# Loading a mixture-of-experts layer's weights in eight transfers placed along the attention, in place of one

### What is the reference?

```python
q = _ln(latents, sa_ln_g, sa_ln_b)
x = latents + _mha(q, q, sa_in_w, sa_in_b, sa_out_w, sa_out_b)
qc = _ln(x, ca_q_ln_g, ca_q_ln_b)
kv = _ln(tokens, ca_kv_ln_g, ca_kv_ln_b)
x = x + _mha(qc, kv, ca_in_w, ca_in_b, ca_out_w, ca_out_b)
h = _ln(x, g, b); logits = h @ rw.T + rb
vals, idx = top_k(logits, 2); gates = softmax(vals)
h1 = gelu(einsum('nd,efd->enf', h, fc1_w) + fc1_b)      # e = 8 experts, f = 512
eo = einsum('enf,edf->end', h1, fc2_w) + fc2_b
out = x + sum over the two chosen experts of gate * eo
```

### Which lines change?

`load_fc` becomes eight steps, `load_fc:0` to `load_fc:7`, one for each expert, of 514 KB each. They are issued on ACT's queue as before. In the list the step behind `mT:0` is gone, and the eight stand each behind a `scores` step: behind 21, 14, 26, 46, 62, 52, 51 and 34. The old wait stands only in front of the first. DVE's `stage` waits for all eight. Without the `load_fc` steps the two lists are the same.

```diff
-    neg:0 max:16 warm:2 max:20 warm:3 mT:0 load_fc:0 warm:2 qkl:3 k:1 warm:4 max:21 warm:2 scores:6 max:22 warm:4
+    neg:0 max:16 warm:2 max:20 warm:3 mT:0 warm:2 qkl:3 k:1 warm:4 max:21 warm:2 scores:6 max:22 warm:4 scores:5
...
+    max:24 pv:1 max:41 oc:0 neg:1 scores:22 max:30 mT:1 warm:3 scores:23 max:44 pv:9 max:28 scores:21 load_fc:0
...
                 elif kind == "load_fc":
-                    act.wait_ge(m_filled, M_RING["qk0", 0] + 1)
-                    act.wait_ge(s_filled, max(S_RING["qk0", g] for g in range(1, G)) + 1)
-                    act.dma_start(fc_sb[:, :, :], fc_w).then_inc(fc_loaded, 16)
+                    if n == 0:
+                        act.wait_ge(m_filled, M_RING["qk0", 0] + 1)
+                        act.wait_ge(s_filled, max(S_RING["qk0", g] for g in range(1, G)) + 1)
+                    act.dma_start(fc_sb[:, n], fc_w[:, n]).then_inc(fc_loaded, 16)
...
                 elif kind == "stage":
                     o = ORDER[step]
-                    dve.wait_ge(fc_loaded, 16)
+                    dve.wait_ge(fc_loaded, 16 * E)
```

More of the change, by code:

```diff
@@ L72 @@
     max:5 clear:1 warm:4 max:4 max:0 warm:1 v:0 max:6 clear:2 max:3 warm:3 max:2 warm:4 max:1 v:1 qk0:3 ctx_hat:0
-    neg:0 max:16 warm:2 max:20 warm:3 mT:0 load_fc:0 warm:2 qkl:3 k:1 warm:4 max:21 warm:2 scores:6 max:22 warm:4
-    scores:5 max:19 warm:2 scores:0 warm:1 max:17 warm:1 scores:4 warm:1 max:23 warm:3 scores:7 max:18 fill:0
-    clear:3 warm:2 max:14 ctx_T:0 scores:3 max:12 neg:2 warm:1 pv:3 mT:2 max:8 max:10 max:13 warm:1 q:1 scores:1
-    pv:2 scores:2 max:15 scores:19 warm:1 max:9 warm:3 scores:18 max:11 warm:1 ctx_vA:0 max:31 scores:16 max:27 pv:0
@@ L77 @@
-    scores:17 max:24 pv:1 max:41 oc:0 neg:1 scores:22 max:30 mT:1 warm:3 scores:23 max:44 pv:9 max:28 scores:21
-    max:40 pv:8 scores:20 max:29 pv:11 max:25 scores:11 max:26 pv:10 scores:13 max:46 warm:3 max:45 neg:3 oc:2
-    scores:10 oT:0 scores:12 warm:2 max:43 scores:8 pv:5 max:42 mT:3 scores:9 max:47 pv:6 max:63 scores:14 warm:2
-    max:59 ctx_k:0 scores:15 max:48 pv:4 neg:5 scores:27 max:58 pv:7 max:62 oc:1 scores:30 oT:2 scores:26 warm:2
-    max:57 scores:29 warm:2 mT:5 max:56 warm:2 scores:31 max:60 pv:13 scores:28 max:61 ctx_vB:0 neg:7 scores:24
@@ L82 @@
[L82 to L106, removed]
@@ L107 @@
-    store:3 comb:2 gather:5 comb:4 store:4 comb:7 store:1 gather:6 comb:5-6 store:2 store:5 store:7 store:0 store:6
+    neg:0 max:16 warm:2 max:20 warm:3 mT:0 warm:2 qkl:3 k:1 warm:4 max:21 warm:2 scores:6 max:22 warm:4 scores:5
+    max:19 warm:2 scores:0 warm:1 max:17 warm:1 scores:4 warm:1 max:23 warm:3 scores:7 max:18 fill:0 clear:3 warm:2
+    max:14 ctx_T:0 scores:3 max:12 neg:2 warm:1 pv:3 mT:2 max:8 max:10 max:13 warm:1 q:1 scores:1 pv:2 scores:2
+    max:15 scores:19 warm:1 max:9 warm:3 scores:18 max:11 warm:1 ctx_vA:0 max:31 scores:16 max:27 pv:0 scores:17
@@ new lines @@
+    max:24 pv:1 max:41 oc:0 neg:1 scores:22 max:30 mT:1 warm:3 scores:23 max:44 pv:9 max:28 scores:21 load_fc:0
+    max:40 pv:8 scores:20 max:29 pv:11 max:25 scores:11 max:26 pv:10 scores:13 max:46 warm:3 max:45 neg:3 oc:2
+    scores:10 oT:0 scores:12 warm:2 max:43 scores:8 pv:5 max:42 mT:3 scores:9 max:47 pv:6 max:63 scores:14 load_fc:1
+    warm:2 max:59 ctx_k:0 scores:15 max:48 pv:4 neg:5 scores:27 max:58 pv:7 max:62 oc:1 scores:30 oT:2 scores:26
+    load_fc:2 warm:2 max:57 scores:29 warm:2 mT:5 max:56 warm:2 scores:31 max:60 pv:13 scores:28 max:61 ctx_vB:0
@@ new lines @@
+    neg:7 scores:24 pv:15 scores:25 max:50-51 pv:14 mT:7 max:52 scores:47 pv:12 oc:3 oT:1 scores:46 load_fc:3 max:55
+    scores:44 warm:2 oT:3 scores:40 max:35 warm:1 scores:45 warm:1 osT:0 max:54 warm:1 scores:42 max:49 pv:23
+    scores:58 kc_diag:0 max:53 neg:6 proj:0 scores:41 scores:43 pv:22 mT:6 scores:63 ln:2 max:37 scores:62 load_fc:4
+    pv:20 scores:59 scores:56 pv:21 hat:2 max:38 warm:1 hT:2 max:36 oc:5 scores:57 max:32 q:2 scores:61 pv:29
+    scores:60 max:39 pv:31 max:33 scores:52 load_fc:5 scores:48 pv:28 scores:54 max:34 neg:4 pv:30 oc:7 max:66
@@ new lines @@
+    scores:53 max:67 warm:1 mT:4 max:64 warm:1 scores:49 max:65 oT:5 scores:51 load_fc:6 warm:1 max:70 scores:55
+    pv:26 max:69 scores:50 pv:24 max:68 scores:39 scores:38 pv:27 max:77 scores:32 neg:8 mT:8 pv:25 oc:6 scores:33
+    max:71 scores:37 oT:7 neg:9 pv:19 max:79 scores:36 mT:9 pv:16 scores:34 load_fc:7 max:78 scores:35 pv:18 max:76
+    scores:65 oT:6 pv:17 oc:4 neg:11 mT:11 scores:66 max:74 scores:64 warm:1 oT:4 max:75 warm:1 max:73 max:72 osT:1
+    pv:32 neg:10 proj:1 pv:33 oc:8 scores:69 scores:67 ln:3 oT:8 scores:75 hat:3 scores:68 warm:3 mT:10 scores:73
@@ new lines @@
+    pv:35 hT:3 scores:74 pv:34 oc:9 q:3 scores:71 scores:70 pv:39 pv:38 oT:9 oc:11 scores:72 warm:1 pv:36 oT:11
+    pv:37 max:81 max:83 oc:10 warm:1 oT:10 max:80 max:86-87 warm:3 osT:2 max:82 warm:1 max:85 neg:12 warm:2 proj:2
+    ln:4 max:84 warm:6 mT:12 max:89 max:91 hat:4 warm:2 max:88 neg:13 warm:1 max:90 mT:13 neg:14 warm:4 scores:78
+    hT:4 max:95 warm:2 max:93 split:0 scores:76 warm:1 router:0 scores:77 pv:41 mT:14 scores:81 rank:0 max:94 pv:40
+    oc:12 scores:80 max:92 prefix:0 scores:79 pv:43 scores:84 sel:0 neg:15 warm:1 mT:15 scores:82 pv:42 oc:13 oT:12
@@ new lines @@
+    scores:83 words:0 warm:1 pv:45 pv:44 oc:14 stage:0-1 scores:86-87 gates:0 scores:85 stage:2 xT:0 warm:2 pv:46
+    oT:13 fc1:0 pv:47 fc1:1 oc:15 fc1:2 sel:1 oT:14 stage:3 fc2:0 stage:4 fc2:1 sel:2 xT:1 fc1:3 fc2:2 oT:15 stage:5
+    fc1:4 stage:6 fc2:3 osT:3 fc1:5 stage:7 fc1:6 proj:3 fc2:4 ln:5 stage:8 save:0 fc2:5 stage:9 xT:2 hat:5 sel:3
+    fc1:7 warm:1 fc2:6 save:1 hT:5 stage:10 fc1:8 fc2:7 router:1 fc1:9 save:2 rank:1 fc2:8 xT:3 stage:11-12 fc2:9
+    fc1:10 stage:13 prefix:1 fc1:11-12 fc2:10 fc1:13 stage:14 sel:4 fc1:14 words:1 fc2:11-13 split:1 stage:15 xT:4
@@ new lines @@
+    stage:16-17 fc2:14 fc1:15 save:3 fc1:16-17 gT:0 stage:18 sel:5-6 fc1:18 fc2:15 stage:19 warm:2 fc2:16 stage:20
+    xT:5 fc2:17 stage:21 fc2:18 save:4 gates:1 fc1:19-21 xT:6 stage:22 sel:7 fc2:19 fc1:22 save:5 stage:23 fc2:20
+    stage:24 fc2:21-22 stage:25 fc1:23-24 stage:26 fc1:25 xT:7 save:6 fc2:23 stage:27 fc1:26 fc2:24 fc1:27 save:7-8
+    stage:28 save:9-10 fc2:25 stage:29 save:11 fc1:28 save:12-19 gather:0 save:20 fc2:26 save:21-22 gather:1 save:23
+    gather:2 fc1:29 save:24 fc2:27 save:25 fc2:28 gather:3 fc2:29 b2:0 save:26-27 comb:0 comb:3 save:28 gT:1 save:29
@@ L108 @@
+    comb:1 b2:1 gather:4 gather:7 store:3 comb:2 gather:5 comb:4 store:4 comb:7 store:1 gather:6 comb:5-6 store:2
+    store:5 store:7 store:0 store:6
 """
```

### Where does the old version spend its time?

The page is one execution under the profiler, slowest core; times in us unless marked ns, Lnnn a source line. Parts: engine busy times, 40 slices in busy tenths (PEclk is TensorE's granted clock), DMA queues, the critical chain, the costliest instruction groups (busy, mean ns, idle before and its releaser), DMA issues.

```text
span 308.3 us, 5370 instructions
## 1 busy us (share of the span) xinstructions
PE 272.7 (88%) x1748; PEld 149.1 (48%) x1748; DVE 215.2 (70%) x439; ACT 164.4 (53%) x290; POOL 53.2 (17%) x103
## 2 busy tenths in 40 slices
PE   7999239999999999999999997999898699999820
PEld 2454012233323453343543662368787588788810
DVE  4589214599989987774652999788688869773352
ACT  3553113366677689878676145764544415836300
POOL 3243000000000402010230055000025000222263
PEclk9999955599999999999999998999999989999975
DMA  7000980012002000210002100000000000111222
GB/s 243 4 0 2 415 305 0 0 36 73 0 4 56 12 0 5 58 49 6 3 3 53 52 6 2 4 0 19 25 12 28 18 26 11 51 44 39 69 59 77
DMA packets 12091, 14.41 MB, mean 47 GB/s; under 512 B 2277, under 2 KB 9633, under 8 KB 11937
## 3 DMA queue, kind: packets, MB, share of 16 engines
q1 hardware_dynamic: 11121, 8.39, 9.3%
q10 hardware_dynamic: 432, 4.63, 4.0%
q0 software_dynamic: 512, 1.05, 1.4%
HBM read 7.17 MB, written 2.49 MB: 31 GB/s over the span
## 4 chain that ended last, share of the span: by engine, by line
PE 69%; DVE 16%; DMA 6%; issue 5%; POOL 2%; DVEq 1%; POOLq 0%; ACT 0%; SPq 0%
PE ps_o L1124 10%; PE ps_r L1104 9%; PE ps_o L987 8%; PE ps_r L1062 7%; PE ps_r L1205 6%; PE ps_r L1196 5%; DMA q_tile<-max_rows 4%; PE ps_x L1179 4%; PE ps_x L962 3%; DVE sel L904 2%; PE ps_r L998 2%; PE ps_r L1074 2%; PE ps_o L1131 2%; PE ps_o L1136 2%; DVE staged L891 2%
## 5 line engine op out<-in xcount | busy, mean ns | idle before, releaser
L658 ACT ACTIVATE probs<-ps_r 128x1024 f32<-128x1024 f32 (+1 forms) x88 | 84.4, 985 | 40.5 <-PE ps_r L1104 37.2
L800 DVE TENSOR_REDUCE row_max<-ps_r 128x2 f32<-128x1024 f32 x64 | 75.6, 1221 | 28.0 <-PE ps_r L1062 27.0
L700 ACT ACTIVATE parts<-ps_r,staged 128x128 f32<-128x128 f32 x120 | 33.6, 374 | 19.8 <-PE ps_r L1196 19.5
L1104 PE MATMUL ps_r<-q_tile,k_tile 32*128 32x512 f32 x128 | 31.5, 508 | 10.2 <-DMA q_tile<-max_rows 10.1
L1196 PE MATMUL ps_r<-rows_T,staged 128*128 128x128 f32 x240 | 32.2, 280 | 5.2 <-DVE staged L891 4.4
L987 PE MATMUL ps_o<-ones_bf 128*128 128x512 bf16 x105 | 34.7, 416 | 0.2 <-ACT o_raw L668 0.2
L1124 PE MATMUL ps_o<-probs,v_aug 128*9 128x512 f32 x256 | 34.3, 609 | 0.0
L1196 PEld LDWEIGHTS ps_r<-rows_T,staged 128*128 128x128 f32 x240 | 29.1, 192 | 7.8 <-DVE staged L891 6.3
L1062 PE MATMUL ps_r<-k_tile,q_tile 32*128 32x512 f32 x128 | 31.7, 508 | 0.6 <-DVE row_max L800 0.6
L1205 PE MATMUL ps_r<-staged,parts 128*128 128x128 f32 x240 | 31.7, 284 | 0.0
L1205 PEld LDWEIGHTS ps_r<-staged,parts 128*128 128x128 f32 x240 | 30.6, 201 | 0.7
(11 more groups left out here) (169 smaller groups left out, 334.3 us busy)
## 6 DMA issues: line engine op xcount, KB each, us to landing
fc_sb<-fc_w ACTq DMA_DIRECT2D x1, 4112.0 KB, 13.2
q_tile<-parts SPq DMA_DIRECT2D x36, 64.0 KB, 2.1
places_out<-rows_out SPq DMA_DIRECT2D x30, 64.0 KB, 1.5
k_tile<-parts SPq DMA_DIRECT2D x12, 64.0 KB, 7.6
x_sb<-x SPq DMA_DIRECT2D x2, 256.0 KB, 4.3
fc_sb<-w_rep SPq DMA_DIRECT2D x1, 512.0 KB, 5.1
q_tile<-max_rows SPq DMA_DIRECT2D x32, 8.0 KB
out<-x_sb SPq DMA_DIRECT2D x8, 64.0 KB
```

The lines of the kernel that those rows point to most:

```text
L658: nc.scalar.activation(probs[:, i:i + w], ps_r[:, slot("s", r), 0:w], ACT.Exp, scale=SCALE).then_inc(s_read, 1)
L700: ins = nc.scalar.activation(hidden[:, n % HIDDEN, c], ps_r[:, slot("s", r), 0, c * P:c * P + P], ACT.Gelu, bias=staged[:, o % STAGES, 2 * ...
L800: nc.vector.tensor_reduce(heads[:, 2 * pair:2 * pair + 2, t], ps_r[:, slot("m", r)], AX.X, ALU.max).then_inc(m_read, 1)
L1104: mm = nc.tensor.matmul(ps_r[:, to, a], keys, q_tile[rows_j, b, g, :], start=True, stop=True, tile_position=(32 * j, 0))
```

### How long did it take before?

| | us |
|---|---|
| median of 3 runs | 310.65 (308.17 to 312.11) |
| the profiled execution | 310.01 |
| its span, from the first to the last instruction | 308.3 |
| what lies around the span | 1.7 |

### Did it help?

Change in run time: -5.4%.

The changed kernel took 293.18 us (median of 4 runs, 292.99 to 293.35) against 309.85 us for the kernel before, beside it. The ratio is 0.946, with a 95% interval of 0.939 to 0.952: faster by 5.4%. The prediction was 294.5 us, with a range of 290 to 301. The profiled execution took 293.31 us, its span 291.6 us; before it was 310.01 and 308.3.

A forecast was written before the change was run, and what follows sets the result against it. The prediction took PE's 10.1 us wait for row maxima, late beside the expert-weight load, and the half clock behind it as the bound. From 310.0 us, 16 given back and 0.5 spent made 294.5 us, range 290 to 301.

The forecast's parts named there:

- What bounds it: First scores: PE waits 10.1 us, once, for 16 KB of row maxima, late because the 4112 KB load is in flight.
- The rival that the load is not the cause: At the first scores, the maxima are late for a reason of their own and the wait stays: 310 us, chance 0.05.
- the rule: DMA engines take turns between queues packet by packet, so a small transfer need not wait for the whole load.
- The wait is paid twice: At the first scores: once as idle time, again as some 18 us of products at half clock behind it.
- the prediction's ends: Time given back from 33.21 to 61.63 us: 18.6 us if all idle goes, 10.1 if only the long wait goes.
- The rival of a clock that stays low: After the first scores' wait, the clock stays low or another engine sets the pace: 300.4 us, chance 0.15.
- The 16 us: Given back by moving the load: PE's stretch from 33.1 us ends at 44.6 instead of 61.1; 16.5 us, taken as 16.
- The 0.8 us taken for handing over between engines: An allowance in the full-clock stretch behind the first scores, for handing over in a ring of three places.
- One sign of being right: Between 33 and 60 us, DVE was to be busy for over 4.5 of 5 us.
- The pieces' cost, 0.5 us: For the eight pieces at their new places: 0.3 us for issues on ACT and 0.2 us for collisions.
- The rival of SP's queue: The next maxima, mT:2, stand behind k:1 and fill on SP, so their scores wait: 298 us, chance 0.05.
- Pieces too dear: Rival: each piece colliding with a wanted transfer costs 3.7 us with the clock; all eight give 325.5 us, chance 0.03.

The follow-up runs named there:

- e2: The kernel before, its expert-weight load still one transfer but issued behind the third copy of maxima, where the change has its first piece: 291.88 us against 310.56.
- e6: The kernel before, its single long-row load issued only some 2 us later, behind step k:1 on ACT: 293.65 us against 310.60.
- e3: The kernel before, load unmoved, with 45 more products of ones in front of the first scores to keep PE at work: 302.72 us against 310.56.
- e5: The kernel before, its load at the old place in rows of 4096 bytes, the 4 numbers left of each expert sent later: 301.15 us against 310.60.
- e1: The changed kernel's eight pieces, all issued back to back at the load's old place: 305.42 us against 310.56 for the kernel before.
- e4: The changed kernel's eight pieces, issued back to back where its first piece stands: 296.99 us, ratio 0.943 to the kernel before.
- e10: The short-row load at the old place, with 12 more products of ones in front of the first scores: 295.00 us against 309.16 for the kernel before.
- e8: The changed kernel run again unaltered, on one chip with the single transfer at the first piece's place: 293.34 us against 310.60 for the kernel before.
- e7: The kernel before with its load as one transfer at the first piece's place, run again beside the changed kernel: 292.46 us against 310.60.
- e9: The changed kernel with its seventh piece moved behind scores 39: 292.62 us against 309.16 for the kernel before.

### Why was the prediction right, point by point?

- **What bounds it.** Right. The single wait at the maxima was the load's doing: with the load elsewhere (e2), or issued 1.5 us later (e6), it is gone. The rival that the load is not the cause has fallen.
- **How the load does it.** The prediction left this open between the rule and the rows. Both hold. The queues do take turns (16 rows of the load and 4 small packets in a microsecond), and with turns of 1.2 us the maxima still landed within 0.1 us of the load. So the rule did not speak against blaming the load, as the prediction had it; its remark that a handful of long turns could eat up the whole load was the right reading. "The whole load must pass first" holds for the long rows only. The one collision of a piece that was found cost 0.7 to 1.0 us, below the 1.65 us that the prediction had as the price if all must pass. The landing of a piece is 3.6 us, over twice an eighth of 13.2; the 64 KB transfers, which took 2.1 us, suggest a part that does not shrink with the size, but this was not measured.
- **The wait is paid twice.** Right, and the sizes too: e3 puts the clock's half at 7.8 us, where the prediction's ends (18.6 and 10.1 us) left up to 8.5 for it. The rival of a clock that stays low has fallen with it.
- **The 16 us.** A little short: 17.7 us came back in the stretch. The term that was mis-sized is the pace at full clock: 44.6 us was worked out for PE's product in front of the ninth reduction, and it came at 44.00, though the stretch began 0.57 us late. The 0.8 us taken for handing over between engines were not needed, as DVE had under 1.3 us of idle among the eight, and the half microsecond of room for the first maxima was enough. One sign of being right was set too high: DVE was to be busy for over 4.5 of 5 us in the stretch, and from 35 to 40 us it was so for 4.30.
- **The pieces' cost, 0.5 us.** It is 0.7 to 1.0 us, by another split. The issues cost nothing that the trace shows: ACT issues a piece while its own exponential still runs (the first at 59.41 us, the exponential at 59.35 for 1.02 us), so 0.3 us was too much. The collision was taken at 0.2 us, on the ground that maxima are copied one to three exponentials ahead of a piece and are in by then. That step failed for one piece of the eight: between the copy and the issue stands SP's queue, and it was 2.1 us behind, so that the piece was issued 0.07 us after the maxima. (Two other pieces, issued at 101.18 and 129.25 us, 0.5 and 0.4 us after a move of maxima, cost no wait.) This is a sign of being wrong on the prediction's own list, a wait for `max_rows` behind a piece, at a twentieth of the old size. The rival of SP's queue named the right queue and the wrong place: `mT:2`, behind `fill`, had no wait in the changed kernel. In e6, with the load beside it, it had one.
- **Pieces too dear.** One collision, not four; and the clock did not fall at it. The mechanism of that rival is real, though: e5 shows 2.5 us of idle turned into 8 us.

In sum: 16 - 0.5 = 15.5 us was forecast; 17.7 - 1.0 came, less the late start and with the half microsecond at the end, 16.7 us of the span. That the forecast, 294.5 us, came within 1.2 us of the profiled 293.31 is in part luck: too little given back and too little spent have opposite signs.

### What carries over to other kernels?

A large load beside a tiny transfer that the matrix engine waits for made the tiny one late here: by 10.1 us of wait with rows of 32,896 bytes, by 2.5 us with rows of 4 KB, by nothing with the load issued 1.5 us later. So issue the load after the tiny transfer, or in short rows, and check the move's issue time on its own queue, not the time at which its data are ready. A wait of the matrix engine is to be priced with the half clock that may follow it; products of ones in the wait show that part by themselves. Several DMA issues in a row on an engine that also computes held that engine (5.0 us for eight in e1); spread between its instructions they were free here.

### What did the runs show that was not expected?

- A transfer of 514 KB cost ACT 0.33 us to issue where it stood alone, but eight in a row took 4.99 us (0.62 each, e1) and 4.36 us (0.55 each, e4).
- Behind an idle of 2.5 us the clock halved (e5), and it stayed at 0.50 from 38 to 54 us, in which PE was at work nearly all the time. The fall came 2 us after PE had begun again. With the idle filled (e10) it did not fall.
- A short idle does not always do it, and not even for the same program. The earlier trace rows has 0.35 us of work in 2 us late in the attention and a fall behind it. The same place has the first two lines here in the profiled execution of the changed kernel, where the clock stays, and the last two in e8, the same kernel, where it falls:

```profile
171.00:173.00 2.00, 0.81 (x17) 0.50 (x14) 1.86 (x6) 1.51 (x2) 0.28 (x1) 1.00 0.03 8
173.00:175.00 2.00, 1.38 (x13) 0.78 (x9) 1.90 (x6) 0.67 (x1) 0.44 (x2) 1.00 0.00 0
...
171.00:173.00 2.00, 0.59 (x14) 0.33 (x10) 1.86 (x6) 1.40 (x2) 0.00 (x0) 1.00 0.01 4
173.00:175.00 2.00, 1.59 (x3) 0.81 (x4) 1.86 (x7) 0.77 (x1) 0.75 (x3) 0.52 0.00 0
```

e2, e7 and e9 have the fall there too. So a difference of a few tenths of a per cent between these versions can be one of executions; what decides it is not known.
